# Three places for x, and the last two graphs' residuals on VectorE

### What is the reference?

```python
h = relu(einsum('ts,bsh->bth', adj, x @ Wg0 + bg0))
h = relu(einsum('ts,bsh->bth', adj, h @ Wg1 + bg1))
for p in range(1, 5):                       # LSTM over windows of p nodes
    wins = h[:, :nw * p, :].reshape(B * nw, p, H)
    h = h.at[:, idx, :].set(lstm_last(Wih[p-1], Whh[p-1], ..., wins))
x = layernorm(x + h)
q, k, v = heads(x @ W)
out = softmax(q @ k.T / sqrt(32) + mask) @ v
return layernorm(x + out)
```

### What was edited?

x gets a ring of three places, in a part of the buffer that nothing else uses. The load of group 2 has no wait; the load of group g waits for the product of group g - 3; group 4's load is issued ahead of the two large weight loads. In the attention, VectorE adds the residual of the last two graphs (before: of the last one, and GpSimd of the last but one). VectorE takes the last but one graph's statistics and averages at the head of the last graph's slot, ahead of its reciprocal.

```diff
@@ -146,7 +146,7 @@
             return region[:, at * BANK:(at + n) * BANK].rearrange("p (n c) -> p n c", c=BANK)
 
 
-        x_tile = part(early, 0, 2)
+        x_tile = part(early, 25, 3)
         ax_sb = part(early, 2, 2)
         h0_pre = part(early, 4, 1)
         h0 = part(early, 5, 2)
@@ -214,7 +214,7 @@
         wt_hi = sem("wt_hi")
         wt_lo = counter("wt_lo")
 
-        x_in = [sem(f"x_in_{n}") for n in "01"]
+        x_in = [sem(f"x_in_{n}") for n in "012"]
         ax_made = counter("ax_made")
         ax_out = counter("ax_out")
         h0_made = counter("h0_made")
@@ -378,9 +378,9 @@
 
             return 2 * s.k + s.stream if s.p == SKIPS and pair.number == 1 else None
 
-        def transfers(turn, later=0):
-
-            return turn.times(8, 8 * later + 16 - 8 * turn.ring(2, later))
+        def transfers(turn):
+
+            return 16 * (turn.number // 3 + 1)
 
         WT = [("ih", 0)] + [(kind, p) for p in range(1, SKIPS) for kind in ("ih", "hh")]
         WT_TURN = {2: [0], 6: [1], 8: [2], 10: [3], 12: [4], 14: [5], 16: [6]}
@@ -426,9 +426,10 @@
 
             def load_x(g):
 
-                sp.wait_ge(ax_made, seen(g.times(1, -1)))
-                sp.dma_start(by_graph(x_tile[:, g.ring(2)]),
-                             x[bass.ds(g.times(GB), GB)].rearrange("b t d -> t b d")).then_inc(x_in[g.ring(2)], 16)
+                if g.number >= 3:
+                    sp.wait_ge(ax_made, seen(g.number - 2))
+                sp.dma_start(by_graph(x_tile[:, g.ring(3)]),
+                             x[bass.ds(g.times(GB), GB)].rearrange("b t d -> t b d")).then_inc(x_in[g.ring(3)], 16)
 
             sp.dma_start(w0[:], Wg0).then_inc(weights_in, 16)
             sp.dma_start(by_graph(x_tile[:, 1]), x[GB:2 * GB].rearrange("b t d -> t b d")).then_inc(x_in[1], 16)
@@ -438,11 +439,12 @@
             sp.dma_start(w_nat[:, 0:BANK].rearrange("k (g d) -> k g d", d=D),
                          Wih[0].rearrange("(g k) d -> k g d", g=4)).then_inc(first_lstm_in, 16)
             load_x(Turn(3))
+            load_x(Turn(4))
             sp.dma_start(w_nat[:, BANK:4 * BANK].rearrange("k (n d) -> k n d", d=D),
                          Wih[1:SKIPS].rearrange("p (g k) d -> k (p g) d", g=4)).then_inc(lstm_in, 16)
             sp.dma_start(w_nat[:, 4 * BANK:7 * BANK].rearrange("k (n d) -> k n d", d=D),
                          Whh[1:SKIPS].rearrange("p (g k) d -> k (p g) d", g=4)).then_inc(lstm_in, 16)
-            for g in turns(sp, 4, 4, NG - 1, NG - 1, 2):
+            for g in turns(sp, 5, 5, NG - 1, NG - 1, 2):
                 load_x(g)
 
 
@@ -543,7 +545,7 @@
                     if g >= 3:
                         inverse_deviation(0, g)
                 for t in graph_at(n, 4):
-                    if t == B - 1:
+                    if t >= B - 2:
                         break
                     g, slot = t // GB, t % GB
                     pool.wait_ge(attended_made, seen(t + 1))
@@ -927,8 +929,16 @@
                 for b in range(GB):
                     moments_of(0, g, b)
 
+            def last_but_one_moments():
+
+                dve.wait_ge(y_made, seen(B - 1))
+                stats_of(1, NG - 1, GB - 2, y[:, (NG - 1) % 3])
+                moments_of(1, NG - 1, GB - 2)
+
             def attention_slot(n):
                 resid_graphs = [(g, b) for g in group_at(n, 4) for b in (0, 1)] + [(g, b) for g in group_at(n, 5) for b in (2, 3)]
+                if graph_at(n, 5) == [B - 2]:
+                    last_but_one_moments()
                 for t in graph_at(n, 4):
                     dve.wait_ge(weighed_made, seen(t + 1))
                     weighed = bank[:, sums_at(t), 0:HEADS * VW].rearrange("p (h w) -> p h w", h=HEADS)
@@ -936,8 +946,9 @@
                     dve.wait_ge(attended_made, seen(t - 1))
                     nc.vector.reciprocal(rec[:, t % 2], weighed[:, :, HD]).then_inc(rec_made, 1)
                 for t in graph_at(n, 5):
-                    dve.wait_ge(y_made, seen(t + 1))
-                    stats_of(1, t // GB, t % GB, y[:, t // GB % 3])
+                    if t != B - 2:
+                        dve.wait_ge(y_made, seen(t + 1))
+                        stats_of(1, t // GB, t % GB, y[:, t // GB % 3])
                 for g, b in resid_graphs:
                     if b == 0:
                         dve.wait_ge(resid_made, seen(g + 1))
@@ -950,8 +961,9 @@
                                             weighed[:, :, 0:HD],
                                             rec[:, t % 2].rearrange("p (h o) -> p h o", o=1).broadcast_to([128, HEADS, HD]),
                                             ALU.mult).then_inc(attended_made, 1)
-                    if t == B - 1:
-                        dve.wait_ge(attended_made, seen(B))
+                    if t >= B - 2:
+                        dve.wait_ge(attended_made, seen(t + 1))
+                        dve.wait_ge(out_made, seen(t // GB - 2))
                         nc.vector.tensor_tensor(y[:, t // GB % 3, of(t % GB)], attended[:, t % 2], x1[:, t // GB % 4, of(t % GB)],
                                                 ALU.add).then_inc(y_made, 1)
                 for t in graph_at(n, 0):
@@ -961,7 +973,8 @@
                     nc.vector.tensor_tensor(by_head(masked[:, t % 2]), bank[:, SCORES:SCORES + HEADS, 0:T],
                                             rows_of(mask[:], HEADS), ALU.add).then_inc(masked_made, 1)
                 for t in graph_at(n, 5):
-                    moments_of(1, t // GB, t % GB)
+                    if t != B - 2:
+                        moments_of(1, t // GB, t % GB)
                 for g, b in resid_graphs:
                     moments_of(0, g, b)
                 for t in graph_at(n, 0):
@@ -1153,10 +1166,10 @@
                 if exists(g):
                     if g.number == 0:
                         pe.wait_ge(setup_out, 1)
-                    pe.wait_ge(x_in[g.ring(2)], transfers(g))
+                    pe.wait_ge(x_in[g.ring(3)], transfers(g))
 
                     pe.wait_ge(ax_out, seen(g.times(1, 0)))
-                    per_graph(AX, x_tile[:, g.ring(2)], adj_t[:], ax_made)
+                    per_graph(AX, x_tile[:, g.ring(3)], adj_t[:], ax_made)
                 if g.number == 2:
                     pe.wait_ge(other_weights_in, 16 * OTHER_LOADS)
                 if exists(g, 1):
```

### Where does the old version spend its time?

The page is one execution under the profiler, slowest core; times in us unless marked ns, Lnnn a source line. Parts: engine busy times, 40 slices in busy tenths (PEclk is TensorE's granted clock), DMA queues, the critical chain, the costliest instruction groups (busy, mean ns, idle before and its releaser), DMA issues.

```text
span 497.0 us, 10204 instructions
## 1 busy us (share of the span) xinstructions
PE 479.9 (97%) x3284; PEld 415.5 (84%) x3284; DVE 396.0 (80%) x1002; ACT 370.1 (74%) x787; POOL 175.2 (35%) x298
## 2 busy tenths in 40 slices
PE   7899999989999999999999999999999999999994
PEld 6788888868888899999877788778898898898883
DVE  1578888877788778778776798898899988899884
ACT  2477777767676767676755745699999999999995
POOL 1101111100000000000000035367999999999855
PEclk9999999999999999999999999999999999999998
DMA  7511110000000000000000000000111221111102
GB/s 179 162 43 44 47 56 5 0 23 1 1 0 1 0 2 2 0 1 2 0 0 2 1 22 21 21 23 23 44 44 46 64 65 45 44 44 45 44 23 65
DMA packets 29972, 15.61 MB, mean 31 GB/s; under 512 B 960, under 2 KB 29920, under 8 KB 29920
## 3 DMA queue, kind: packets, MB, share of 16 engines
q1 hardware_dynamic: 28896, 14.36, 10.0%
q10 hardware_dynamic: 1024, 0.61, 0.5%
HBM read 10.76 MB, written 4.19 MB: 30 GB/s over the span
## 4 chain that ended last, share of the span: by engine, by line
PE 68%; DVE 17%; issue 7%; ACT 4%; DMA 2%; POOL 1%; DVEq 0%; POOLq 0%
PE bank L1276 10%; PE bank L1023 9%; PE bank L1028 9%; PE bank L1033 9%; PE bank L1029 9%; PE bank L1249 7%; PE bank L1239 5%; DVE late L814 4%; DVE late L801 3%; DVE late L805 2%; DVE late L797 2%; ACT late L613 2%; DMA early<-in_x 2%; PE bank L1165 2%; PE bank L1116 1%
## 5 line engine op out<-in xcount | busy, mean ns | idle before, releaser
L607 ACT ACTIVATE late<-bank,gate_bias 128x512 f32<-128x512 f32 (+1 forms) x252 | 143.2, 637 | 29.0 <-PE bank L1116 26.6
L1028 PE MATMUL bank<-seq_hi,wih_hi 128*128 128x512 f32 (+1 forms) x240 | 90.0, 375 | 0.9 <-ACT late L607 0.7
L1033 PE MATMUL bank<-seq_lo,wih_hi 128*128 128x512 f32 (+1 forms) x240 | 88.2, 367 | 0.0
L1029 PE MATMUL bank<-seq_hi,wih_lo 128*128 128x512 f32 (+1 forms) x240 | 87.8, 366 | 0.0
L538 POOL TENSOR_TENSOR early<-seq_hi,seq_lo 128x512 f32<-128x512 f32 x16 | 20.9, 1307 | 187.9 <-DVE seq_lo L826 187.9
L613 ACT ACTIVATE late<-late 128x512 f32<-128x512 f32 (+1 forms) x72 | 41.9, 582 | 58.4 <-DVE late L805 37.8
L703 ACT ACTIVATE late<-late,neg_max 128x128 f32<-128x128 f32 x256 | 81.5, 394 | 2.7 <-DVE neg_max L969 1.1
L814 DVE SCALAR_TENSOR_TENSOR late<-late 128x512 f32<-128x512 f32 (+1 forms) x72 | 47.4, 659 | 23.4 <-ACT late L613 19.5
L1276 PEld LDWEIGHTS bank<-early,late 128*128 128x128 f32 x512 | 63.3, 192 | 2.0 <-issue 0.5
L1276 PE MATMUL bank<-early,late 128*128 128x64 f32 x512 | 64.2, 269 | 0.1
L1028 PEld LDWEIGHTS bank<-seq_hi,wih_hi 128*128 128x128 f32 x240 | 45.2, 188 | 9.1 <-ACT late L607 2.6
(11 more groups left out here) (103 smaller groups left out, 970.3 us busy)
## 6 DMA issues: line engine op xcount, KB each, us to landing
early<-in_x SPq DMA_DIRECT2D x31, 256.0 KB, 2.8
out_x<-late SPq DMA_DIRECT2D x15, 256.0 KB, 2.2
early<-in_L_gnn_Wih SPq DMA_DIRECT2D x1, 768.0 KB, 7.1
early<-in_L_gnn_Whh SPq DMA_DIRECT2D x1, 768.0 KB, 8.8
early<-in_x ACTq DMA_DIRECT2D x1, 256.0 KB, 3.4
early<-in_L_gnn_Wih SPq DMA_DIRECT2D x1, 256.0 KB, 3.8
wqkv<-in_L_gnn_W ACTq DMA_DIRECT2D x1, 192.0 KB, 5.6
out_x<-late SPq DMA_DIRECT2D x1, 192.0 KB, 2.0
```

Of the source, the lines that this page charges most:

```text
L607: nc.scalar.activation(gates[:, s.stream, gate, 0:COLS[s.p]], bank[:, gates_at(s, pair) + gate, 0:COLS[s.p]], ACT.Tanh, bias=gate_bias[:, ...
L1028: nc.tensor.matmul(dst, hi, x_hi, start=start, stop=False)
L1029: nc.tensor.matmul(dst, lo, x_hi, start=False, stop=False)
L1033: return nc.tensor.matmul(dst, hi, x_lo, start=False, stop=stop)
```

### How fast was the old version?

| what | before |
|---|---|
| median of 3 runs | 500.21 us (499.73 to 501.93) |
| profiled execution: time, span | 499.09 us, 497.0 us |
| busy: TensorE, VectorE, ScalarE, GpSimd | 97%, 80%, 74%, 35% |
| TensorE busy from 0 to 6, 6 to 12, 12 to 18, 18 to 24 us | 6.00, 4.85, 5.31, 4.94 us |
| TensorE busy from 24 to 30, and to 60, in each 6 us | 6.00 us |
| DMA, 12 to 18 us | 300 GB/s |
| granted TensorE clock | 0.997 of full speed |

### What happened to the run time?

Change in run time: -0.37%.

The changed kernel takes 497.57 us (median of 13 executions, 496.22 to 498.07); the kernel before, 499.7 us in the same comparison (13 executions, 498.05 to 501.93). The ratio is 0.9963, 95% interval 0.9948 to 0.9978: 1.1 to 2.6 us faster, a gain of 0.37% (0.22 to 0.52%). The profiled execution takes 497.80 us, of which the profile's span covers 496.1 us (before 499.09 and 497.0 us), at a mean granted clock of TensorE of 0.994 of full speed (before 0.997).

The account below looks back on a forecast made before the run. The prediction saw the change act on TensorE's waits for x in the first 20 us and a VectorE-GpSimd chain in the last 15: 500.2 - 2.5 - 0.5 = 497.2 us, taken as 497.3, between 496.3 and 499.6.

Parts of the forecast that it names:

- Faster by over 0.5%: Outcome class for the whole kernel's time, given chance 0.57, against 0.40 for within 0.5% and 0.03 for slower.
- All three waits of TensorE for x go and the stage keeps it: 2.54 us.: First 20 us: waits of 0.79, 0.26 and 1.49 us before groups 2, 3 and 4 vanish, moving the whole stage up.
- The small loads would come late and stall more than is won.: Rival at the start: earlier x loads delay small weights and Wqkv, stalling groups 1 and 2; 501 us; slower given 0.03.
- The two inverse deviations move up by 0.5 us, and the time with them.: Last 15 us: averages of three graphs out near 491.2, not 491.72, so GpSimd's two closing operations come about 0.5 us earlier.
- The last graph's own statistics: At the end: they slip by about 0.3 us but should still come while GpSimd works on the three graphs.

Follow-up runs that it names:

- the changed kernel with a filled idle time: Whole change plus seven identity products on TensorE, into an unread bank, in its 2 us idle time near 99 us; 496.75 us, ratio 0.9946 against the kernel before.

### Why the prediction came out as it did

The main cause of the outcome is that TensorE no longer waits at the start for the loads of x, the largest of which stood behind two weight loads of 768 KB. With the three places for x and the new order of the loads alone the kernel took 497.71 us against 498.72 us (ratio 0.9960, 0.9935 to 0.9986), as much of a gain as the whole change in the same round (0.9959); the new end alone gave 1.0012 (0.9984 to 1.0041).

The forecast was 497.3 us, from a time before of 500.2 us and gains of 2.5 us at the start and 0.5 us at the end. Measured were 497.57 us against 499.7 us, a gain of 2.1 us by the medians (1.1 to 2.6 by the ratio's interval). That the time itself was missed by only 0.3 us is in part luck: the gain was some 0.8 us smaller than forecast, and the kernel before, over 13 executions, was 0.5 us faster than the three executions from which the forecast started. "Faster by over 0.5%", which was given the larger chance, did not come: the gain was 0.37%.

- *All three waits of TensorE for x go and the stage keeps it: 2.54 us.* In the pair of profiles the three waits shrank by 2.07 us to one of 0.47 us, and the first LSTM product moved from 22.62 to 20.11 us, 2.51 us. Of the five other traces with three places one has a wait of 0.21 us and four have none. The mechanism held. The size holds for that pair only: in another execution with two places the wait was 0.62 us and the first LSTM product came at 20.37 us, about as early as with three places (20.11 to 20.36), so the term was read from one execution in which the waits were long. Over many executions the three places alone are worth less than 2.5 us: 1.0 us by the medians, 2.0 us by the ratio.
- *The small loads would come late and stall more than is won.* They did come late, but stalled less. The first product that needs the biases starts at 6.85 to 7.35 us in the six traces with three places, at 6.25 and 6.45 us in the two with two places; in three of the six TensorE waits 0.42 to 0.88 us for a bias. The sum had put this at nothing. In the pair of profiles it is already in the 2.51 us.
- *The two inverse deviations move up by 0.5 us, and the time with them.* This is the step that failed. They did move: from the last but one graph's reciprocal to the last store's issue it took 4.21 us instead of 4.80, 0.59 us less. The last graph's own statistics slipped by 0.24 us and were in time, as forecast. But the step took the last store to be as long as before. It landed later: from its issue to the end 3.53 us instead of 2.58, 0.95 us more. With the new end VectorE runs three instructions more (1600 in the trace instead of 1597). In the four traces with these 1600 a load of instructions ran 1.5 to 1.6 us after the last store's issue, among its packets; in the three traces with the old end that load came only 1.6 to 1.9 us after the end of the span. With 40 semaphore increments added at the head of VectorE's program no load ran there, the 3.53 us became 2.56 us, and the time of the changed kernel with a filled idle time went from 496.75 to 495.99 us. So the load beside the store is what made it land later. That three more instructions brought it there fits with this and was not tested by itself. The term of 0.5 us came out at zero within what these runs can tell: with the old end, the same start and the same filling the kernel took 496.75 us as well. The parts add up to that only with the time outside the span, 2.05 to 2.16 us with the old end and about 1.74 us with the new one: 0.59 us won before the store's issue and some 0.36 us outside the span, against 0.95 us lost at the store. Why the part outside the span is shorter stays open.
- *The clock* was not in the sum. In the profile of the change it fell from 2.4 to 1.2 GHz after 2.08 us of idle time near 100 us and took 1.25 us of the 2.51 us back; in the profile before it did not fall after 2.06 us. In this pair only the changed kernel lost time to it, so the pair shows less than the medians: 0.9 us by the spans, 1.3 us by the times. Whether the clock is a term of the change over many executions stays open. Beside the experiments 36 of 46 executions of the kernel before had a mean clock of 0.994 or less, and 12 of 24 with three places and no filling. But a gain stays at an equal clock: 1.0 us between the mean spans at 0.997 or 0.998, 2.9 us at 0.990 or 0.991, with the three places alone.

The Trainium skill, DMA: Bandwidth & Descriptors, section Queues, rings and completion order, says that a copy is split over up to 16 rings, one on each DMA engine, and that each engine goes round its queues packet by packet. By that, one packet of another queue on one engine holds back that engine's share of a store, and the store is done when its last share is; the trace agrees as far as it goes, with single packets after the bulk and a landing of 3.0 instead of 2.1 us; it does not show which DMA engine carried which packet. The Trainium skill, Runtime: NRT & Kernel Launch, section Instruction fetch mechanics, says that instructions are loaded by DMA in blocks of 16 KiB while the engine executes. The traces agree on the loading. On the size they agree for one of the two queues that carry instructions (0.44 MB in 27 packets in the profile of the changed kernel, about 16 KB each) and differ for the queue of the load beside the store (0.21 MB in 26 packets, about 8 KB each); there the measurement decides.

### What carries over to other kernels?

Look at what stands ahead of a load on its own queue, not only at its wait: here a third place paid because it let small, urgent loads be issued ahead of large ones that had time. No run tried the new order with two places, so the share of the order alone is not known. A gain in the last microseconds counts only when the last store lands; look in the DMA view for anything beside it. Here an instruction load there delayed the end by about 0.95 us, and 40 cheap instructions far from the end moved it away. A wait for DMA that was read in one profile has the size of that execution (here 2.54 us in one and 0.62 us in another): read it in a second before it enters a sum.
